# Eight-headed attention: the place of a tile's turned rows and logits among the score cycles, and the routing batches

## The diff under test

Tile u-2's rows are now turned after the fifth cycle of unit u, and not after its eighth. The logits are a turn of their own after the seventh cycle of the same unit, and not part of the mix of the next one. Batches are 4, 4, 3, 2, 1, 1 and 1 tiles and not 4, 4, 3, 3, 1 and 1; four of them (before: three) are ranked inside the loop of units. `choose` moves from the end of VectorE's part of a unit to the start of it, gates and slots come one unit earlier, and so do the sends; on GpSimd `row_power` now stands ahead of the sends. After the last unit the order of the steps changes on every engine: GpSimd sends the fourth batch ahead of `with_reciprocals(NU - 1)`.

```diff
--- before.py
+++ after.py
@@ -1074,30 +1074,32 @@
     STACKED = 16 * 3 * HU
     LOGITS, RANKS, COUNTS = P, 160, 192
 
-    BATCHES = [range(0, 4), range(4, 8), range(8, 11), range(11, 14), range(14, 15), range(15, 16)]
+    BATCHES = [range(0, 4), range(4, 8), range(8, 11), range(11, 13), range(13, 14), range(14, 15), range(15, 16)]
+    INSIDE = 4
+    TURN_AT = 10
+    LOGITS_AT = 14
 
     turn = {}
     for u in range(NU):
         for s in range(STEPS):
+            if s == TURN_AT and u >= 2:
+                turn["turned", u - 2] = len(turn)
             if s == ROWS_AT:
                 turn["mix", u] = len(turn)
+            if s == LOGITS_AT and u >= 2:
+                turn["logits", u - 2] = len(turn)
             turn["scores", u, s] = len(turn)
-        if u >= 2:
-            turn["turned", u - 2] = len(turn)
-    turn["mix", NU] = len(turn)
     turn["turned", NU - 2] = len(turn)
-    turn["ranks", 3] = len(turn)
-    turn["mix", NU + 1] = len(turn)
+    turn["logits", NU - 2] = len(turn)
+    turn["ranks", 4] = len(turn)
     turn["turned", NU - 1] = len(turn)
-    turn["ranks", 4] = len(turn)
-    turn["mix", NU + 2] = len(turn)
     turn["ranks", 5] = len(turn)
+    turn["logits", NU - 1] = len(turn)
+    turn["ranks", 6] = len(turn)
     for u in range(1, NU):
         turn["rows", u] = turn["mix", u - 1]
-    for j in range(NU):
-        turn["logits", j] = turn["mix", j + 3]
-    for n in range(3):
-        turn["ranks", n] = turn["mix", BATCHES[n][-1] + 4]
+    for n in range(INSIDE):
+        turn["ranks", n] = turn["mix", BATCHES[n][-1] + 3]
 
     def done(*key):
         return turn[key] + 1
@@ -1249,11 +1251,13 @@
                 return pe.matmul(B[t % 2][0:HU * TC, 0:P], negm[u % 2][:, :, :].rearrange("p h j -> p (h j)"), ident_f[:, :],
                                  start=True, stop=True)
 
-            def logits(j, t):
+            def logits(j):
+                t = turn["logits", j]
                 pe.wait_ge(b_ok, done("turned", j))
+                pe.wait_ge(b_ok, t - 1)
                 for f in range(FC):
                     mm = pe.matmul(B[t % 2][:, LOGITS:LOGITS + E], xt[:, f, :], gw[:, f, :], start=f == 0, stop=f == FC - 1)
-                return mm
+                mm.then_inc(b_ps, 1)
 
             def rank(n, t):
                 N = len(BATCHES[n]) * E
@@ -1266,9 +1270,7 @@
 
                 t = turn["mix", u]
                 wait(pe, b_ok, t - 1)
-                if 0 <= u - 3 < NU:
-                    mm = logits(u - 3, t)
-                for n in range(3):
+                for n in range(INSIDE):
                     if turn["ranks", n] == t:
                         mm = rank(n, t)
                 if u + 1 < NU:
@@ -1328,10 +1330,12 @@
                     of, c = (u, i // 2 - 1) if i >= 2 else (u - 1, TC - 1)
                     if of >= 0:
                         (row_sums if i % 2 else product)(of, c)
-                    if i == ROWS_AT // 2 - 1:
+                    if i == TURN_AT // 2 - 1 and u >= 2:
+                        turn_rows(u - 2)
+                    if i == ROWS_AT // 2 - 1 and (u + 1 < NU or u == BATCHES[INSIDE - 1][-1] + 3):
                         mix(u)
-                    if i == CYCLES - 1 and u >= 2:
-                        turn_rows(u - 2)
+                    if i == LOGITS_AT // 2 - 1 and u >= 2:
+                        logits(u - 2)
                     if u == 0 and i < TC:
                         a_quad(1, i)
                     elif i % 2:
@@ -1340,14 +1344,13 @@
                             a_quad(ahead, j)
             product(NU - 1, TC - 1)
             row_sums(NU - 1, TC - 1)
-            mix(NU)
             turn_rows(NU - 2)
-            last_rank(3)
-            mix(NU + 1)
+            logits(NU - 2)
+            last_rank(4)
             turn_rows(NU - 1)
-            last_rank(4)
-            mix(NU + 2)
             last_rank(5)
+            logits(NU - 1)
+            last_rank(6)
 
         @block.scalar
         def _(act):
@@ -1364,14 +1367,17 @@
             def mix_out(u):
                 t = turn["mix", u]
                 act.wait_ge(b_ps, t + 1)
-                if 0 <= u - 3 < NU:
-                    ins = act.activation(score[:, u - 3, :], B[t % 2][:, LOGITS:LOGITS + E], ACT.Copy)
-                for n in range(3):
+                for n in range(INSIDE):
                     if turn["ranks", n] == t:
                         ins = ranks_out(n, t)
                 if u + 1 < NU:
                     ins = rows_out(u + 1, t)
                 ins.then_inc(b_ok, 1)
+
+            def logits_out(j):
+                t = turn["logits", j]
+                act.wait_ge(b_ps, t + 1)
+                act.activation(score[:, j, :], B[t % 2][:, LOGITS:LOGITS + E], ACT.Copy).then_inc(b_ok, 1)
 
             def last_ranks_out(n):
                 t = turn["ranks", n]
@@ -1428,15 +1434,19 @@
                 for i in range(CYCLES):
                     weights(u, 2 * i)
                     weights(u, 2 * i + 1)
-                    if i == ROWS_AT // 2 - 1:
+                    if i == TURN_AT // 2 - 1 and u >= 2:
+                        turned_out(u - 2)
+                    if i == ROWS_AT // 2 - 1 and (u + 1 < NU or u == BATCHES[INSIDE - 1][-1] + 3):
                         mix_out(u)
+                    if i == LOGITS_AT // 2 - 1 and u >= 2:
+                        logits_out(u - 2)
                     if u:
                         if i == 1:
                             result(u - 1)
                         if i == 2:
                             totals(u - 1)
-                            for n in range(3):
-                                if u == BATCHES[n][-1] + 4:
+                            for n in range(INSIDE):
+                                if u == BATCHES[n][-1] + 3:
                                     gate_weights(n)
                         if i == 3:
                             logarithm(u - 1)
@@ -1445,25 +1455,22 @@
                     if u >= 2:
                         if i == 6:
                             high_rows(u - 2)
-                        if i == 7:
-                            turned_out(u - 2)
             result(NU - 1)
             totals(NU - 1)
             logarithm(NU - 1)
             first_reciprocals(NU - 1)
-            mix_out(NU)
             turned_out(NU - 2)
-            high_rows(NU - 2)
-            gate_weights(3)
-            last_ranks_out(3)
-            mix_out(NU + 1)
-            turned_out(NU - 1)
+            logits_out(NU - 2)
             gate_weights(4)
             last_ranks_out(4)
-            high_rows(NU - 1)
-            mix_out(NU + 2)
+            high_rows(NU - 2)
+            turned_out(NU - 1)
             gate_weights(5)
             last_ranks_out(5)
+            high_rows(NU - 1)
+            logits_out(NU - 1)
+            gate_weights(6)
+            last_ranks_out(6)
 
         @block.vector
         def _(dve):
@@ -1588,16 +1595,19 @@
             dve.tensor_scalar(neg_gam[:, :], gam[:, :], -1.0, None, ALU.mult).then_inc(ng_ok, 1)
             F.queries(dve, X, 2)
             for u in range(NU):
+                for n in range(INSIDE):
+                    if u == BATCHES[n][-1] + 3:
+                        choose(n)
                 if u + 1 < NU:
                     maxima(u + 1, 2)
+                if u >= 2:
+                    row_statistics(u - 2)
                 if u == 3:
                     dve.wait_ge(const_ok, 6 + KEPT)
                     dve.wait_ge(w_in, 48)
                     dve.tensor_scalar(start[:, :], numbers[:, 0:E], float(R.capacity), None, ALU.mult).then_inc(start_ok, 1)
                     dve.wait_ge(start_ok, 1)
                     done_step(dve.tensor_copy(carry[:, :], start[:, :]))
-                if u >= 2:
-                    row_statistics(u - 2)
                 if u + 1 < NU:
                     maxima(u + 1, 3)
                 if u >= 2:
@@ -1612,26 +1622,24 @@
                     maxima(u + 2, 1)
                 if u + 3 < NU:
                     F.queries(dve, X, u + 3)
-                for n in range(3):
+                for n in range(INSIDE):
                     if u == BATCHES[n][-1] + 3:
-                        choose(n)
-                    if u == BATCHES[n][-1] + 4:
                         gates(n)
                         place_batch(n)
+            choose(4)
             row_statistics(NU - 2)
             normal_rows(NU - 2)
-            choose(3)
+            gates(4)
+            place_batch(4)
             normalise(NU - 1)
-            gates(3)
-            place_batch(3)
+            choose(5)
             row_statistics(NU - 1)
             normal_rows(NU - 1)
-            choose(4)
-            gates(4)
-            place_batch(4)
-            choose(5)
             gates(5)
             place_batch(5)
+            choose(6)
+            gates(6)
+            place_batch(6)
             tile_table()
 
         @block.gpsimd
```

(17 more changed lines are left out.)

## What the kernel has to compute

```python
def _L1_xattn_ref(q, k, v, gamma):
    N_HEAD = 8
    ...
    qk = jnp.einsum('bhdq,bhdl->bhql', qh, kh) * scale
    sm = jax.nn.softmax(qk, axis=-1)
    ret = jnp.einsum('bhql,bhdl->bhdq', sm, vh)
    ret = ret.reshape(B, Dv, Lq)
    return gamma * ret

def _L1_ffn_ref(x, gate_w, gate_b, bias, w1, b1, w2, b2):
    ...
    scores = xf @ gate_w.T + gate_b + bias
    top_scores, top_idx = jax.lax.top_k(scores, TOP_K)
    gates = jax.nn.softmax(top_scores, axis=-1)
    ...

    x = x + _L1_xattn_ref(_layernorm(x, axis=-1), ctx_2048, ctx_2048, L1_xattn_gamma)
    x = x + _L1_ffn_ref(_layernorm(x, axis=-1), L1_ffn_gate_w, L1_ffn_gate_b, L1_ffn_bias, L1_ffn_w1, L1_ffn_b1, L1_ffn_w2, L1_ffn_b2)
```

## The kernel as it stood

| what | value |
| --- | --- |
| three runs, median (lowest, highest) | 835.9 us (834.76, 838.54) |
| profiled execution, its own time | 833.65 us |
| span of the profiled execution | 831.9 us |
| mean granted TensorE clock | 0.959 of full speed |
| TensorE busy in the span | 737.7 us (89%) |
| VectorE, ScalarE, GpSimd busy | 582.1, 398.7, 362.7 us |

### Its profile

How to read it: one execution, slowest core, us unless ns; L and a number is a source line. 1 busy time by engine, 2 the same in 40 slices (tenths; PEclk the granted TensorE clock), 3 DMA queues, 4 the chain that set the end, 5 groups by cost and what they waited for, 6 DMA issues and landing times. The chain is left out here.

```text
span 831.9 us, 14262 instructions
## 1 busy us (share of the span) xinstructions
PE 737.7 (89%) x4265; PEld 305.5 (37%) x4265; DVE 582.1 (70%) x1094; ACT 398.7 (48%) x744; POOL 362.7 (44%) x358
## 2 busy tenths in 40 slices
PE   3988898899999999798999999999961799999993
PEld 1433343344444444211222222222231455555551
DVE  5667877798585869487988888998756255555552
ACT  2534433474555545366777767767750222222220
POOL 4455555421101031355655668567465033333333
PEclk9999999999999999899999999999985799999998
DMA  8999662004636287133334255444343578879954
GB/s 305 282 125 258 237 215 102 1 0 153 222 137 238 105 316 272 47 95 99 90 100 105 82 147 154 106 129 131 101 160 132 96 123 128 127 120 131 132 84 62
DMA packets 114166, 117.51 MB, mean 141 GB/s; under 512 B 54824, under 2 KB 78248, under 8 KB 113840
## 3 DMA queue, kind: packets, MB, share of 16 engines
q1 hardware_dynamic: 102992, 94.48, 39.7%
q0 software_dynamic: 10384, 22.02, 15.9%
q10 hardware_dynamic: 720, 0.13, 0.1%
HBM read 43.61 MB, written 59.56 MB: 124 GB/s over the span
## 5 line engine op out<-in xcount | busy, mean ns | idle before, releaser
L1402 ACT ACTIVATE t_room<-l_b 128x512 f32<-128x512 f32 x256 | 139.0, 594 | 42.1 <-PE l_b L1297 41.4
L1910 POOL DMA_INDIRECT out<-ex_y,t_tag x39 | 61.1, 1567 | 124.4 <-DMA out<-ex_y,t_tag 63.8
L1806 PE MATMUL ex_hp<-w1h,h_stack 128*128 x312 | 78.2, 320 | 17.6 <-DVE ex_hl L1859 16.7
L1475 DVE TENSOR_REDUCE l_negm<-l_a 128x2 f32<-128x1024 f32 x64 | 75.1, 1218 | 10.0 <-PE l_a L1242 10.0
L1826 PE MATMUL ex_yp<-w2h,ex_ht 128*128 (+1 forms) x234 | 76.2, 380 | 5.1 <-DVE ex_ht L1870 4.2
L1845 ACT ACTIVATE ex_hf<-ex_pre 128x352 f32<-128x352 f32 x39 | 19.4, 496 | 118.5 <-DVE ex_pre L1865 118.5
L1475 DVE TENSOR_REDUCE h_negm<-l_a 128x2 f32<-128x1024 f32 x56 | 65.9, 1220 | 11.2 <-PE l_a L1242 11.2
L1308 PE MATMUL l_pv<-t_room,l_vt 128*32 128x512 f32 x512 | 70.2, 620 | 0.0
L1316 PE MATMUL l_sm<-t_room,ones_f 128*32 128x512 f32 x512 | 69.4, 614 | 0.0
L795 PE MATMUL ps_st<-f_xt,wg 128*128 128x512 fp8e4 x256 | 65.7, 379 | 2.7 <-ACT f_y L843 2.7
L795 PE MATMUL ps_r<-f_xt,wg 128*128 128x512 fp8e4 x256 | 65.7, 379 | 0.0
(11 more groups left out here) (257 smaller groups left out, 1494.7 us busy)
## 6 DMA issues: line engine op xcount, KB each, us to landing
slots_x<-empty SPq DMA_DIRECT2D x8, 2376.0 KB, 11.2
slots_x<-empty SPq DMA_DIRECT2D x7, 2112.0 KB, 13.4
h_stack<-h_parts SPq DMA_DIRECT2D x96, 64.0 KB
l_stack<-l_parts SPq DMA_DIRECT2D x96, 64.0 KB, 2.0
f_stage<-in_w SPq DMA_DIRECT2D x8, 704.0 KB, 7.2
w1l<-in_ctx SPq DMA_DIRECT2D x8, 512.0 KB, 8.2
f_stage<-in_w SPq DMA_DIRECT2D x8, 512.0 KB
h_kf<-in_ctx SPq DMA_DIRECT2D x16, 256.0 KB, 3.1
```

The costliest lines, as they stand in the source:

```text
L1402: act.activation(weights_at(u, c, h)[:, :], B[t % 2][:, :], ACT.Exp, scale=SCALE).then_inc(b_ok, 1)
L1475: dve.tensor_reduce(negm[u % 2][:, 2 * half:2 * half + 2, j], A[half][:, :, :], AX.X, ALU.max, negate=True)\
L1806: mm = pe.matmul(HP[i % 2][:, 0:H], xt[i % AHEAD][:, xp * FC + f, :], w1p[wp][:, bass.ds(e, 1), f * H:(f + 1) * H], start=k == 0, stop=k = ...
L1910: pool.indirect_dma_start(out=out, out_offset=bass.IndirectOffsetOnAxis(ap=tags[i % TAGS][:, 0:1].bitcast(U32), axis=0), in_=y[i % YS][:, ...
```

## A guess before measuring

TensorE was taken to set the pace of the head attention, busy 96.38 of 100 us. Waits for xn of 1.4 to 1.9 us in 13 units gave 18 to 25 us, the end even: 857 us, range 845 to 866.

## Measured

New time over old: 1.0595, so slower.

The changed kernel takes 884.75 us (median of ten runs, 878.99 to 890.23) where the kernel before takes 834.79 us (ten runs): a ratio of 1.0595, 95% interval 1.0564 to 1.0627. The profiled executions are 831.9 and 883.9 us long, 52.0 us apart.

The account below looks back on a forecast made before the run.

Parts of the forecast that it names:

- The wait for xn: Units 2 to 14: TensorE stands still for xn, 1.4 to 1.9 us each, 18 to 25 us over 13 units.
- The lower bound: Wait for xn in a unit: 1.4 us, with xn at 525.1 in a short run and wanted at 523.71.
- The clock: TensorE in the head attention: the work stays the same and is only moved; no time set for a clock change.
- The slack: Each unit hides about 0.5 us of new waiting, about what emptying the turned bank adds (0.3 to 0.6 us).
- The end of the stage: After the last unit: chain put off by about 5 us, last sends queue less; even, within 3 us.
- The rival: xn early enough in most units, waits vanish, early sends save 5 us: 831 us; faster by over 0.5% given 0.1.

## Looking back

### Why the prediction had the direction and missed the size

The forecast was 857 us, with a range of 845 to 866; the kernel took 884.75. The main cause of the slowdown is TensorE standing for the normalised rows xn. The change puts the transposes of xn behind the fifth of a unit's eight score cycles, and VectorE makes xn only behind the maxima of the fourth cycle's quad. TensorE waited for it 13 times, 21.4 us in all, and these gaps also brought its granted clock down. With the turn two cycles and the logits one cycle later, and the rest of the change left in, the kernel took 856.7 us where the changed one took 884.75 and the one before about 835: 28 of the 50 us. The other 22 us belong to the rest of the change: about 6 to the end of the stage, and the greater part to waits in the units, whose cause was not separated.

Point by point:

- **The wait for xn.** The forecast was 1.4 to 1.9 us in each of 13 units, 18 to 25 us. The trace has 13 waits with 21.4 us, 1.37 us in a plain unit. This step was right, and so was its reason: with xn moved ahead of the maxima on VectorE, TensorE's order untouched, the waits fell to 2.7 us and the kernel, in a single run, to 860.7 us. In the size there is some luck. The lower bound took the short xn to end at 525.1, while 524.49 and 0.54 us give 525.03 and a wait of 1.32 us. Thirteen plain waits of 1.37 us would be 17.8 us, just under the range; longer ones of up to 2.82 us in eight units, which the forecast did not set apart, made 21.4 of it. The Trainium skill (PSUM — Partial Sum Buffer, section "Engine vs sequencer instructions") says that matmuls start and complete in program order, and that VectorE's and GpSimd's queues are strictly first in, first out. By that rule the scores behind the transposes wait too, ready or not; the trace agrees, with 1.37 us in which TensorE ran nothing.
- **The clock.** The sum had no term for TensorE's clock, so that the same matmuls were taken to last as long as before, and this is the step that failed most. TensorE's busy time in units 2 to 15 rose from 223.7 to 239.8 us for nearly the same work, +16.1 us, with the mean granted clock at 0.92 for 0.99 before: stretches of 3.4 to 6.8 us at the lower of its two levels (1.2 for 2.4 GHz), eight of them. One came after 6.00 us in which TensorE had been busy for 2.72. That the gaps bring it was shown by filling them: with 1.47 us of needless matmuls ahead of each wait the clock was at 0.98, and the kernel, with more work, took 874.0 us, 11 us less. The Trainium skill (TensorE: Matmul & The Clock Gate, section "A second HAM failure mode: psum-queue depth-cycling") describes a kernel in which short idles between groups of matmuls, while it cycles through PSUM banks, were frequent enough to make the clock swing between its levels. That fits this trace, whose longest single wait for xn was 2.8 us.
- **The slack.** The forecast let the emptying of the turned bank vanish in about 0.5 us of slack a unit, read from 96.38 busy us in a stretch of 100. It did not vanish: the score behind it waited 0.47 us in a unit, 5.7 us in all (0.5 before), and the waits for the maxima grew by 2.2 us. A plain unit of the kernel before has next to no slack, 0.04 us of 15.70:

```profile
431.30:447.00 15.70, 15.66 (x114) 4.27 (x110) 13.55 (x17) 12.05 (x25) 9.60 (x11) 1.00 0.38 102
```

  The idle time in the 100 us lay in the longer units, with batch work. So a plain unit grew by 1.76 us, nearly all of the two waits (1.37 and 0.47). The emptying, the maxima and a few small waits are the 7.3 us by which idle time rose beyond the wait for xn (28.7 less 21.4).
- **The end of the stage.** It was taken as even, within 3 us; it is 7.0 us longer (41.7 for 34.7 us). The forecast saw that four sends now stand ahead of the last unit's reciprocals on GpSimd and set against it that the last sends queue less. The reciprocals did come 6.1 us later against the last row sums (8.2 for 2.1). It did not look at the two other waits in the same chain: the last tile's xn needs tile 14's low parts, which stand behind two more sends, and VectorE normalises the last tile only behind the gates and slots of batch 4. Putting back GpSimd's old order alone shortened the end by only 1.8 us and the total not at all (885.9 us); with both engines' old orders, on top of the later turn, the end fell from 40.9 to 36.4 us and the kernel from 856.7 to 852.1 us.

21.4 of wait, 16.1 of clock, 7.3 of other waits and 7.0 at the end make 51.8 of the 52.0 us between the two profiled executions.

These parts are not independent. With the turn and the logits later, units 2 to 15 were still 15.7 us longer than before: 3.3 us of it were busy time, the rest waits, those for the bank's emptying (6.6 us for 0.5) and those for maxima (12.8 us for 7.7) among them. GpSimd's new order was tried as the cause. In it the power of the variance, from which xn is made, waits for VectorE's statistics and the sends come behind it, and VectorE waited 31.9 us for the reciprocals (5.3 before). With the power behind the sends again three units with or after sends became 3.2 us shorter together; but unit 14, with six sends, rose from 16.35 to 22.0 us, and the total stayed at 858.3 us. So this order does not account for the rest. How much of it belongs to the choice at the start of a unit, and how much to the fourth batch inside the loop, was not separated; 6.2 of the 15.7 us lie in the last three units.

The rival, that xn would come early enough in most units, the waits vanish in existing gaps and the early sends shorten the end by 5 us, fell at both steps: xn was waited for in 13 units, and the end grew by 7.0 us.

### What to carry to other kernels

When a step is moved earlier on an engine that runs in order, set the time at which its operand is ready against the new place, in the row of one plain unit: here 1.3 us of difference became 21.4 us of waiting over 13 units. Read the slack from the same plain unit, and not from a stretch that averages over different ones: it was 0.04 us, and hid none of it. Then price what the gaps do to TensorE's clock from the busy time of like stretches: here gaps of 0.7 to 2.8 us in each unit went with a rise of the busy time by three quarters of what they lasted (16.1 for 21.4 us), and 12.8 us of that rise went away with them. At the end of a stage follow every wait of the last tile's chain on every engine: here taking one blocker away showed the next.

### What the runs showed of the hardware that was not expected

TensorE's clock fell to its lower level though no single wait for xn was longer than 2.8 us. Of the four units with a wait of 1.37 us (2, 5, 8 and 12) it held in three; it fell mostly in the units that add batch work to the wait (6, 7, 10, 11 and 13, with 6.8 us each at half clock). Needless bf16 matmuls in the gap, whose result nothing reads, held it up: 10 us at half clock in units 2 to 15 for 44.
